# Eight-core DTW block with a gated mixture of experts: the scan loop keeps two flags per cell, and the walk is composed four rows at a time

**Profiler page.** How to read it: one execution, slowest core, us unless ns; L and a number is a source line. 1 busy time by engine, 2 the same in 40 slices (tenths; PEclk the granted TensorE clock), 3 DMA queues, 4 the chain that set the end, 5 groups by cost and what they waited for, 6 DMA issues and landing times.

```text
span 148.4 us, 2826 instructions; the slowest of 8 cores (145.7 to 148.4 us)
## 1 busy us (share of the span) xinstructions
PE 95.8 (65%) x768; PEld 70.7 (48%) x768; DVE 115.7 (78%) x719; ACT 93.1 (63%) x225; POOL 74.3 (50%) x111
## 2 busy tenths in 40 slices
PE   4889900005250246709864899996958999899970
PEld 4679300004140144406443856553737898576760
DVE  5685400899999999999999679999997869887230
ACT  3467994296499099226645498994882667695500
POOL 6560598325589500942243009779992335375620
PEclk9999975555555555675899599989999999999997
DMA  4699131000000000000000000000000000000005
GB/s 126 194 271 294 42 55 29 0 0 4 2 0 0 0 2 0 0 0 0 7 0 0 0 2 0 7 0 0 0 9 0 4 0 4 0 0 4 0 0 141
DMA packets 6843, 4.45 MB, mean 30 GB/s; under 512 B 1738, under 2 KB 6812, under 8 KB 6828
## 3 DMA queue, kind: packets, MB, share of 16 engines
q1 hardware_dynamic: 6556, 4.07, 10.3%
q10 hardware_dynamic: 144, 0.13, 0.4%
q0 software_dynamic: 128, 0.07, 0.3%
HBM read 3.44 MB, written 0.52 MB: 27 GB/s over the span
## 4 chain that ended last, share of the span: by engine, by line
DVE 63%; PE 14%; DMA 8%; issue 4%; ACT 4%; SPq 2%; POOL 2%; DVEq 0%; ACTq 0%
DVE junk L1248 15%; DVE arena L1186 12%; PE bank L990 8%; DVE RL L1163 6%; DVE arena L1195 5%; DMA Dall<-Dst 5%; DVE arena L1192 4%; DVE run_min L1149 3%; ACT Dst L507 3%; DVE run_min L1171 3%; DVE LF L1154 3%; DMA xt<-x 3%; SPq L290 1%; DVE colpos L1243 1%; PE bank L1003 1%
## 5 line engine op out<-in xcount | busy, mean ns | idle before, releaser
L393 POOL TENSOR_TENSOR made<-chunk_f,made 128x384 f16<-128x384 f32 x24 | 21.6, 914 | 22.7 <-ACT made L661 22.7
L1186 DVE TENSOR_TENSOR arena<-arena 128x32 f32<-128x32 f32 x70 | 22.7, 325 | 9.6 <-DMA Dall<-Dst 9.6
L850 PE MATMUL bank<-RL,spreadM 128*128 128x128 f16 x64 | 13.8, 289 | 24.2 <-DVE RL L1163 24.0
L1248 DVE SCALAR_TENSOR_TENSOR junk<-bank,VH,table 128x128 f32<-128x128 f32 x63 | 22.1, 351 | 3.5 <-ACT table L568 1.3
L559 ACT ACTIVATE run_add<-LF 128x64 f16<-128x64 f16 x35 | 8.8, 253 | 22.6 <-DVE LF L1154 22.5
L850 PEld LDWEIGHTS bank<-RL,spreadM 128*128 128x128 f16 x64 | 8.1, 130 | 28.5 <-DVE RL L1163 28.3
L1192 DVE TENSOR_TENSOR_SCAN arena<-arena,Dall 128x33 f32<-128x33 f32 x70 | 15.0, 215 | 0.0
L393 POOL TENSOR_TENSOR Dall<-xnT,Dall 128x512 f16<-128x512 f32 x9 | 10.4, 1159 | 8.1 <-ACT Dall L746 6.7
L851 PE MATMUL bank<-RL,spreadM 128*128 128x128 f16 x64 | 14.0, 293 | 0.0
L769 PE MATMUL bank<-ident,ones 128*128 128x128 f32 x62 | 10.7, 325 | 4.0 <-POOL ones L344 2.2
L990 PE MATMUL bank<-w,Dall 128*128 128x256 f16 x108 | 13.0, 273 | 0.2 <-POOL Dall L393 0.2
(11 more groups left out here) (279 smaller groups left out, 313.8 us busy)
## 6 DMA issues: line engine op xcount, KB each, us to landing
w1f<-L_ffn_rW SPq DMA_DIRECT2D x2, 512.0 KB, 7.3
w2f<-L_ffn_rW SPq DMA_DIRECT2D x1, 1024.0 KB
xt<-x SPq DMA_DIRECT2D x4, 128.0 KB, 3.5
out<-sq SPq DMA_DIRECT2D x2, 256.0 KB, 3.2
ct<-ctx SPq DMA_DIRECT2D x3, 128.0 KB, 4.1
Dall<-Dst SPq DMA_DIRECT2D x6, 35.0 KB
ct<-ctx ACTq DMA_DIRECT2D x1, 128.0 KB, 2.8
w1f<-L_ffn_sW SPq DMA_DIRECT2D x1, 128.0 KB, 4.9
```

What stands on the lines that cost most here:

```text
L393: return nc.gpsimd.tensor_tensor(o, whole, high, ALU.subtract)
L850: nc.tensor.matmul(pTab[g % 3][:, q, :], spreadM[:, 0, q, :], RL[:, rows, 0:W], start=True, stop=False)
L1186: nc.vector.tensor_tensor(M[:, t, 1:W + 1], R[:, t, 1:W + 1], R[:, t, 0:W], ALU.min).then_inc(mrow, 1)
L1248: nc.vector.scalar_tensor_tensor(out=junk[:, :], in0=far_iota, scalar=VH[:, i + 1:i + 2], in1=table[:, i, :], op0=ALU.is_le, op1=ALU.mult, ...
```

**Starting point.**

| | before |
|---|---|
| time, median of 3 | 152.01 us |
| profiled execution: span of the slowest core | 148.4 us (its own time is not given apart; cores 145.7 to 148.4) |
| busy: DVE / PE / ACT / GpSimd | 115.7 / 95.8 / 93.1 / 74.3 us |
| DVE loop of 70 steps | starts 26.38, last flags 80.78 us |
| walk of 63 steps | 85.83 to 113.3 us |
| granted PE clock (2.4 GHz is 1.00), 30 to 60 us | 0.50, with PE busy 11.07 of 30 us |
| 60 to 75 us | 0.72, with PE busy 9.43 of 15 us |
| 90 to 110 us | 0.92 to 1.00, with PE busy 16.97 of 20 us |

**Computes.**

```python
x = x + tanh(g_xattn) * align(ctx_1024, layernorm(x))     # per batch: 128 x 256 against 128 x 256
x = x + tanh(g_ffn) * moe(layernorm(x))                   # shared expert + top 2 of 8, hidden 128

def align_one(small, large):
    D = pairwise_euclidean(small, large)                  # 128 x 128
    R[i, j] = D[i, j] + min(R[i-1, j], R[i, j-1], R[i-1, j-1])
    # walk back from (127, 127): argmin of (diagonal, up, left), the first of equals
    # expanded[j] += small[i] for every (i, j) on the path
```

**Patch.** In the loop `runs` and `run_edges` are gone; two flag arrays stay, `DF` (diagonal) and `LF` (left). PE adds both, weighted by 1 and 2048, into one PSUM bank as [cell rows of 4, 128 columns] on 128 partitions, two pairs of pieces at a time. After the loop DVE makes the jump codes of all rows in one scan of 512 elements and composes 4 rows in three rounds; PE spreads the composed rows, and the walk has 15 steps, one for 4 rows. A matmul then hands each group its start, and 4 further steps, all groups at once, fill the rows in between. Every low part, except those of the second weights, the routing weights, the biases and the routed logits, is made in PSUM: PE subtracts the f16 high part with a negated identity and ACT copies the rest out. The scaling by `xs` and `gvs` moves into PE operands. 20 of the 24 chunks are issued between the flag matmuls inside the loop.

```diff
-SIDE = 8
+SIDE = 16
             def diagonal(m):
-                nc.vector.tensor_tensor(run_min[:, 2 * m:2 * m + 2, 1:W + 1], R[:, 2 * m:2 * m + 2, 0:W],
+                nc.vector.tensor_tensor(DF[:, 2 * m:2 * m + 2, :], R[:, 2 * m:2 * m + 2, 0:W],
                                         R[:, 2 * m:2 * m + 2, 1:W + 1], ALU.is_le).then_inc(diag_r, 1)
-            def runs(m):
...
-                nc.vector.tensor_tensor_scan(RL[:, rows, :]..., run_add..., run_min..., 0.0, ALU.add, ALU.max)
-            def run_edges(m):
...
-                nc.vector.stream_shuffle(run_min[:, 2 * m:2 * m + 2, 0], RL[:, 2 * m - 2:2 * m, W], shift[1])
 # DVE before the loop
+            nc.vector.memset(gather[:, :, :, :], 0.0).then_inc(ready0, 1)
+            nc.vector.memset(place_row[:, :, :], 0.0).then_inc(ready0, 1)
...
+            for kind, value in enumerate((1.0, -1.0)):
+                nc.vector.tensor_scalar(spread[:, kind, :, :].rearrange("p g (l u) -> p (g l) u", u=SIDE),
+                                        ident[:, :].unsqueeze(2).to_broadcast([P, P, SIDE]), value, None, ALU.mult)
 # PE in the loop
+            def take(n):
+                pe.wait_ge(diag_r, n)
+                pe.wait_ge(left_r, n)
+                for q in (n % 2, n % 2 + 2):
...
+                        for kind, flags in ((0, DF), (1, LF)):
+                            mm = nc.tensor.matmul(pFlags[:, :, W * q:W * q + W], gather[:, kind, q, lanes_of], flags[:, rows, :], ...)
+            def rest(o, high):
+                return nc.tensor.matmul(o, neg[:, :], high, start=False, stop=True, skip_group_check=True)
+            def chunk_rest(n):
+                pe.wait_ge(ch_hi, n + 1)
+                rest(pChunk[n % RING], chunk(n, 0)).then_inc(ch_rest, 1)
+            def step(n):
                 first_products(n)          # six matmuls of 384 columns; waits ch_lo of chunk n - 4
+                if n:
+                    chunk_rest(n - 1)
...
+            for n in range(2, NPAIR + 1):
+                mm = take(n)
+                if n == NPAIR:
+                    mm.then_inc(flags_ps, 1)
+                if 0 <= n - START < INLOOP:      # START, INLOOP = 10, 20
+                    step(n - START)
 # GpSimd
-            for n in range(2 * CHUNKS):
-                pool.wait_ge(ch_hi, n + 1)
-                low(chunk(n, 1), chunk_f[:, n % 3, :], chunk(n, 0)).then_inc(ch_lo, 1)
 # ACT, after the first weights have been scaled and split
+            def chunk_high(n):
+                act.wait_ge(ch_ps, n + 1)
+                nc.scalar.copy(chunk(n, 0), pChunk[n % RING]).then_inc(ch_hi, 1)
+            def chunk_low(n):
+                act.wait_ge(ch_rest, n + 1)
+                nc.scalar.copy(chunk(n, 1), pChunk[n % RING]).then_inc(ch_lo, 1)
 # DVE after the loop
-            for i in range(HS - 1, 0, -1):
...
-                nc.vector.scalar_tensor_tensor(out=junk[:, :], in0=far_iota, scalar=VH[:, i + 1:i + 2], in1=table[:, i, :],
-                                               op0=ALU.is_le, op1=ALU.mult, accum_out=VH[:, i:i + 1])
+            dve.wait_ge(flags_ps, 1)
+            nc.vector.scalar_tensor_tensor(out=roots_at[:, :, :], in0=pFlags, scalar=-0.5 * STEP, in1=steps[:, :, :], ...)
+            nc.vector.tensor_tensor_scan(code[...], spots, spots, -STEP, ALU.max, ALU.max)     # 512 elements
+            for r in range(1, GROUP):
...                                        # two scalar_tensor_tensor and one scan of 128 elements
+            for n, (_, groups) in enumerate(TABLES):
+                dve.wait_ge(tab_ps, n + 1)
+                for g in groups:
+                    dve.wait_ge(walk, NG - g)
+                    nc.vector.scalar_tensor_tensor(out=junk[:, 1:S], in0=iotaS[:, 1:S], scalar=U[:, g + 1:g + 2], in1=pTab[g],
+                                                   op0=ALU.is_le, op1=ALU.mult, accum_out=U[:, g:g + 1])
...                                        # own_u, a matmul, a copy, then
+            for r in range(GROUP - 1, -1, -1):
+                nc.vector.scalar_tensor_tensor(out=junk[:, 1:S], in0=iotaS[:, 1:S], scalar=V[:, r + 1:r + 2], in1=jumps[:, r, 1:S],
+                                               op0=ALU.is_le, op1=ALU.mult, accum_out=V[:, r:r + 1])
...                                        # VB, four matmuls, a copy, then the masks as before
 # GpSimd, once the codes are there
+            low(jumps..., flat[:, 1:GROUP * S], flat[:, 0:GROUP * S - 1]).then_inc(jumps_r, 1)
+            for k, part in enumerate(HALVES):
+                low(w2lo[:, part], w2flat[:, part], w2hi[:, part]).then_inc(w2l_r, 1)
```

More of the change, by code:

```diff
@@ L44, in build_kernel @@
     NPAIR = T // 2
-    NTAB = HS // GROUP
+    NG = HS // GROUP
     TOK = B * S
-    DELAY = 6
     assert S == P and B * QUAD == P and H == P and DM == 2 * P and W * QB == S and T % 2 == 0
+    assert NG * LANES == P and LANES * SIDE == P and GROUP * S == 512
     IDLE = QUAD - 1
@@ L132, in build_kernel @@
         sel3 = sb("sel3", [3 * E, E, P], BF16)
-        spreadM = sb("spreadM", [P, 2, QB, P], F16)
+        neg = sb("neg", [P, P], F16)
+        ident_scaled = sb("ident_scaled", [P, P])
+        ident_ctx = sb("ident_ctx", [P, P])
+        ident_w1 = sb("ident_w1", [P, P])
+        gather = sb("gather", [P, 2, QB, 2 * P - LANES], F16)
+        spread = sb("spread", [P, 2, NG, P], F16)
+        owner = sb("owner", [P, 2, NG])
+        place_row = sb("place_row", [P, GROUP, P], F16)
+        batch = sb("batch", [P, B])
         st = sb("st", [P, B, 6])
@@ L233, in build_kernel @@
-        vd_r, vT, vTc, loc_r, low_r, mask_r, al, x1_r, st2_r, mv2_r, ve2, rs2 = (sem(n) for n in (
-            "vd_r", "vT", "vTc", "loc_r", "low_r", "mask_r", "al", "x1_r", "st2_r", "mv2_r", "ve2", "rs2"))
+        costs, mrow, diag_r, left_r, ends, cross, walk = (sem(n) for n in (
+            "costs", "mrow", "diag_r", "left_r", "ends", "cross", "walk"))
+        sel_r, flags_ps, roots_r, code_r, jumps_r, compose, through_r, tab_ps, own_u_r, v_ps, v_r, vb_r, span_ps, span_r = (
+            sem(n) for n in ("sel_r", "flags_ps", "roots_r", "code_r", "jumps_r", "compose", "through_r", "tab_ps",
+                             "own_u_r", "v_ps", "v_r", "vb_r", "span_ps", "span_r"))
@@ L330, in build_kernel @@
         W_LOADS = 10
+        READY = 9
+        SELECT = 8
+        LANE = 16
+        START, INLOOP, BETWEEN = 10, 20, 2
         B_LOADS = 9
@@ L442, in _ @@
-            for n in range(2 * CHUNKS):
-                pool.wait_ge(ch_hi, n + 1)
-                low(chunk(n, 1), chunk_f[:, n % 3, :], chunk(n, 0)).then_inc(ch_lo, 1)
[L445 to L453, removed]
+            for part in range(2):
+                pool.wait_ge(b_part, 2 * part + 1)
+                low(b2rest[:, :], b2rest[:, :] if part else b2[:, :], b2part[:, part, :]).then_inc(b_part, 1)
@@ L509, in roots, with tokens_high, tokens_low, stretches @@
                                          scale=-2.0).then_inc(dst_r, 1)
-            def tokens_high():
-                act.wait_ge(xnT_r, 2)
-                nc.scalar.copy(xTs[:, 0, :, :], xnT[:, 0, :, :]).then_inc(xh_r, 1)
+            def tokens_high(i):
+                act.wait_ge(tok_ps, i + 1)
+                nc.scalar.copy(xTs[:, 0, i, :, :], pTok[i]).then_inc(xh_r, 1)
+            def tokens_low(i):
+                act.wait_ge(x_rest, i + 1)
+                nc.scalar.copy(xTs[:, 1, i, :, :], pTok[i]).then_inc(xl_r, 1)
+            def stretches():
+                act.wait_ge(vs_r, 1)
+                act.wait_ge(consts, 3)
+                for k in range(B):
+                    nc.scalar.mul(stretch[:, k, :], ident[:, :], xs[:, k:k + 1]).then_inc(stretch_r, 1)
             def weight_squares(n, source, part, column):
@@ L543, in _ @@
                 roots(b)
[L544 to L562, removed]
-                act.wait_ge(tab_ps, g + 1)
-                for part in (slice(GROUP // 2, GROUP), slice(0, GROUP // 2)) if g == NTAB - 1 else (slice(0, GROUP),):
-                    rows = slice(GROUP * g + part.start, GROUP * g + part.stop)
-                    nc.scalar.activation(table[:, rows, :].rearrange("p i (q w) -> p q i w", q=QB),
-                                         pTab[g % 3].rearrange("p q (i w) -> p q i w", i=GROUP)[:, :, part, :], ACT.Copy,
-                                         bias=1.0).then_inc(tab_r, 1)
             def squares_total():
@@ L620, in all_squares, with first_weights_high, first_weights_low, routing_weights @@
                 nc.scalar.copy(wsum[:, 0:4], pSum).then_inc(wsum_r, 1)
-            def scaled(o, i, n, signal):
-                def piece():
-                    act.wait_ge(wscale_r, 3)
-                    nc.scalar.mul(o, i, wscale[:, n:n + 1]).then_inc(signal, 1)
-                return piece
-            def high(o, i, signal, need, ready):
-                def piece():
-                    act.wait_ge(signal, need)
-                    nc.scalar.copy(o, i).then_inc(ready, 1)
```

(241 more changed lines are left out.)

376 lines of the change are left out of this document (148 added, 228 removed).

**Predicted.** TensorE and ScalarE were to replace VectorE as the limit: operands at 43 us, chunks to 71, then 4.5, 0.5, 6 and 3.5 put masks at 85.5 instead of 114.6, so 123, plus 1: 124 us, range 117 to 133.

**Outcome.** The kernel now needs 5.7% less time.

The changed kernel takes 143.52 us (median of 4 runs, 143.22 to 143.70) against 152.2 us: ratio 0.943, 95% interval 0.939 to 0.947. It is faster, by 8.7 us where 28 were forecast. In the profiled execution the slowest core's span is 141.9 us (cores 135.6 to 141.9).

A forecast was written before the change was run, and what follows sets the result against it.

The forecast's parts named there:

- a loop that ends near 62: VectorE's scan loop, without run scans and edge shuffles, ends near 61.5 us, or 62.5 if building the selectors delays its start.
- flags at 71: The flags are complete only behind the twenty chunks, which end at 43 + 28 = 71 us.
- the operands ready at 43 us: ScalarE has the scaled, split operands ready only at 43 us: GpSimd's scales near 27, then about 16 us of copies.
- the twenty chunks in 28 us: Chunks between the flag matmuls: 1.4 us each on TensorE, flag matmuls included, 1.3 on ScalarE; twenty run from 43 to 71.
- composition and tables in 5.0 us: Between flags and walk: codes and composition add 4.5 us, tables 0.5.
- the regrouping in 3.5 us: Behind the walk's 15 steps: the regrouping with 4 more steps takes 3.5 us.
- The direction: The whole kernel: faster by over 0.3% at chance 0.96, within 0.3% at 0.01, slower at 0.03.
- the pace of VectorE's loop: VectorE's loop: two steps take 1.00 us, so 35 pairs need 35 us instead of 54.4.
- 15 steps in 6 us: The walk after the tables: 15 steps at about 0.40 us are 6 us; the old walk cost at most 0.46 a step.
- The clock at 1.2 GHz as the way to lose: TensorE's clock stays low: 2.8 us a chunk, flags at 99, masks near 115, 155 us total; doubted, slower given 0.03.
- masks forecast at 85.5: First mask work on VectorE starts at 85.5 us instead of 114.6, 29 us less, giving 123 us.
- 1 us in reserve: 1 us added to the sum of 123 us for clock and contention, making 124.

**Why the prediction was wrong.**

The main cause of the small gain: the change moved the limit from VectorE to TensorE and what feeds it, and it put the last flag matmuls, which VectorE waits for, behind 20 chunks of product work in TensorE's one order. VectorE was through with its loop at 74.5 us and idled 12.7 us for flags that stood at 87.2. With 14 chunks ahead of them instead of 20, the other six moved behind them, and nothing else changed, the kernel took 134.0 us instead of 143.5, and the way from the distances to the masks shortened by 8.4 us: 5.7 from flags 8.7 earlier and a regrouping 3.0 later, the rest from a contention that this order avoids.

The forecast had this wait: a loop that ends near 62 and flags at 71, behind the chunks. What failed are four terms of its sum: the operands ready at 43 us (51.3), the twenty chunks in 28 us (35.9), composition and tables in 5.0 us (8.9), the regrouping in 3.5 us (6.5).

- **The direction, and the pace of VectorE's loop: right.** Two steps of the loop at 1.0 us were measured at 1.0. With its one stop, at step 20, taken out its scans ran over 34.8 us, with 35 forecast, against 53.7 before. From the flags to the masks it is 22.0 us, with 33.9 before, but 14.5 forecast.
- **The loop's end near 62 us: wrong, and harmless.** At step 20 VectorE waits 7.8 us for the last weight scale. Taking that out gave 143.3 us: the wait for the flags grew to 20.8 us instead.
- **The operands ready at 43 us: the first mis-sized term.** TensorE got to the flag matmuls that had piled up, and to the first chunk behind them, at 51.3, 8.3 us later. The forecast saw 16 us of ScalarE copies behind GpSimd's scales near 27. The scales came at 31.8 on the slowest core, 4.8 late, and the way behind them took 19.5 us: beside the copies stand TensorE's own scaling matmuls in f32, 8.1 us for tokens and context and then about 6 for the first weights, which the sum left out. By their durations a good part of them ran at 1.2 GHz, though this core's clock record shows it only for the weights (last section). The 16 token matmuls took 0.234 us each, after TensorE had waited 12.5 us; at the granted clock of 1.00, 12 matmuls of the same 128 f32 columns took 0.112 each (1.34 us at 105.10). The 8 context matmuls behind them took 4.3 us, the last four of them 0.47 each. From 46 to 48 us the granted clock was 0.50 again, and four matmuls of the first weights took 0.64 each, the later ones 0.32. From these numbers I estimate 2.5 + 1.3 = 3.8 us; no run takes it out. Of the 8.3 us, 3.4 are a slow start (distance matmuls of 421 ns instead of 275), which this core had and core 5 had not. Moving GpSimd's building of the gate selector behind its scales brought 3.5 us.
- **Twenty chunks at 1.4 us: the second.** Undisturbed a chunk with its four flag matmuls took 1.36 us. But from 51.3 to 87.2 us, 35.9 in all where 28 were forecast, TensorE also did the 48 flag matmuls that no chunk goes with (2.7 us, as 32 take 1.79), the scaling and rest of the context (2.1), and the routing products (1.2). With 20 chunks at 1.36 that is 33.2. Another 1.8 us are gaps, waits for ScalarE at its copies of the context (1.3) and at the second weights (0.5); 0.9 is not taken apart. The forecast priced the chunks rightly and left out what else stands in the same order: 7.9 us of the miss.
- **Composition and tables in 5.0 us: 8.9.** Two scans took 1.88 us instead of 0.42 while GpSimd subtracted the second weights. With that work moved ahead, both fell to 0.42 and the masks came 2.9 us earlier; the other 1.0 us is that codes, composition and tables take 5.9 even so. The Trainium skill, SBUF — State Buffer, section "Who interferes with whom", says that a VectorE instruction with two SBUF inputs contends with a GpSimd instruction that reads SBUF; the trace agrees, as the operations beside the scans that read one input from PSUM kept their 0.28 us. Operations stretched in this way, to 1 to 4 us, had been seen in the loop before, but the forecast moved the subtractions out of the loop without asking where they went.
- **15 steps in 6 us: nearly right**, 6.5 measured, 0.5 of it a wait for the tables.
- **The regrouping in 3.5 us: 6.5.** The start matmul stood behind the last chunks, the token matmuls and clock-raising matmuls, and VectorE waited 3.5 us for it. Part of that is the clock: TensorE waited 6.2 us for the composition, the granted clock was 0.50 from 93 to 99 us, and the 30 table matmuls at the head of this queue took 3.2 us, where in the kernel with 14 chunks ahead, at a granted clock of 1.00, they took 1.7.
- **The clock at 1.2 GHz as the way to lose: not where it was feared.** From 51 to 87 us it was granted in full, with TensorE busy 34.1 of the 35.9 us. It came on both sides of that stretch, where TensorE had waited, by the two estimates above for 3.8 us and 1.5.

The terms close: 8.3 + 7.9 + 3.9 + 0.5 + 3.0 = 23.6 us, from masks forecast at 85.5 to masks at 109.1. The forecast time missed by less, 19.5 us, and that is no merit of its mechanism: the sum had 1 us in reserve, the stretch behind the masks took 32.8 us where 33.8 were taken over, and the profiled execution took 1.8 us more than its span, where the forecast went by 3.6 (152.0 and 148.4).

With three edits together (14 chunks ahead instead of 20, the loop without its stop, the gate selector built later) the kernel took 129.4 us. What stays open is how much of the late operands the clock made, and whether the change brings on the slow starts: none was seen in the profiled execution of the kernel before, three in that of the changed one.

**What to carry to other kernels.**

When work leaves the limiting engine, sum up the new limit's whole queue, in its order: the operation that others wait for costs what stands ahead of it, not what it takes itself. Look then at what feeds that queue, scales and f32 preparation included, as a front that did not matter before sets the end now. Where the new limit waits before its work, price that work at the lower clock too, as it ran here on both sides of the chunks. And when a contending operation is moved out of one stage, find the stage it lands in.

**What was not expected of the hardware.**

On cores 1 and 7 of the changed kernel the distance matmuls took 421 ns each, as on core 2, where the recorded clock is 0.50 from 9 to 20 us; yet for cores 1 and 7 the record says 1.00 from 8 to 20 us. The same holds later for the scaling of the tokens. Core 7, with a record of 1.00 from 33 to 37 us, and then core 5, with one of 0.50 from 30 to 34 us:

```profile
L847 PE MATMUL bank<-stretch,xn x16: 421/421/554, 33.2 to 36.6; 128*128 128x128 f32 x16
```

```profile
L847 PE MATMUL bank<-stretch,xn x16: 421/421/550, 30.2 to 33.5; 128*128 128x128 f32 x16
```

So a clock record can miss a fall; the durations of like matmuls (275 or 421 ns for the distances) tell the state. How long TensorE waits for the inputs at the start does not decide it alone: the cores that fell had waited 1.1 to 1.3 us between 5 and 10 us, and the five that did not 0.2 to 1.7. With six more matmuls all eight stayed up in the profiled execution.
